# Second layer-norm statistics gathered in one block after the projections, with finer waits ahead of the expert matmuls

## The edit

`emit_cs`, `emit_s2b` and `emitRows2` are replaced by `emitC`, which runs behind the eight rounds: eight casts into `hbf`, which wait for the last q matmul, since that reads `hbf`; the sums of the casts into `ps_q`; eight squares from `hbf` into `tbf`, and their sums into `ps_q`; then the same row arithmetic. The next chunk's `emitS1`, which writes `ps_q` too, waits for the copy of the mean out of it. In `emitE1` of the later chunks each of the first uses of the four PSUM banks waits for the output sum that read that bank, where the first one waited for all.

```diff
-        def emit_rows(K, key, eps_add, key_m=None, pq=None):
+        def emit_rows(K, key, eps_add, key_m=None):
...
-                    tensor.wait_ge(s_dve.h, ck[c - 1]["attn"][KC - 2])
+                    tensor.wait_ge(s_dve.h, ck[c - 1]["mm_s2b_rdm"])
...
-                if j >= 4:
-                    emit_cs(c, j - 4)
-                if j >= 5:
-                    emit_s2b(c, j - 5)
             emit_q(c, KC - 2)
-            emit_cs(c, KC - 4)
             emit_q(c, KC - 1)
-            emit_cs(c, KC - 3)
-            emit_s2b(c, KC - 5)
-            emit_cs(c, KC - 2)
-            emit_s2b(c, KC - 4)
-            emit_cs(c, KC - 1)
-            for k in range(KC - 3, KC):
-                emit_s2b(c, k)
...
+        def emitC(c):
+            K = ck[c]
+            init(K, "cast")
+
+            for j in range(KC):
+                def _cast(scalar, j=j):
+                    scalar.wait_ge(s_gp.h, K["x2"][j])
+                    if j == 0:
+                        scalar.wait_ge(s_mm.h, K["mm_q"][KC - 1])
+                    ii = scalar.activation(hbf[:, j, :], x2buf(c)[:, j, :], AF.Copy)
+                    s_act.inc(ii)
+                on("scalar", _cast)
+                rec_i(K["cast"], j, s_act)
...
+            def _s1(tensor):
+                tensor.wait_ge(s_dve.h, K["attn"][KC - 1])
+                for k in range(KC):
+                    tensor.wait_ge(s_act.h, K["cast"][k])
+                    ii = tensor.matmul(ps_q[0:1, 0, :], statc[:], hbf[:, k, :],
+                                       start=(k == 0), stop=(k == KC - 1))
...
+            def _sq(scalar):
+                for k in range(KC):
+                    scalar.wait_ge(s_mm.h, K["mm_s1bk"][k])
+                    ii = scalar.activation(tbf[:, k, :], hbf[:, k, :], AF.Square)
...
+            def _s2(tensor):
+                for k in range(KC):
+                    tensor.wait_ge(s_act.h, K["sq2"][k])
+                    ii = tensor.matmul(ps_q[0:1, 1, :], statc[:], tbf[:, k, :],
+                                       start=(k == 0), stop=(k == KC - 1))
...
+            emit_rows(K, "mm_s2b", eps_add=1e-5, key_m="mm_s1b")
             emit_preload(AF.Exp)
...
                     if e == 0:
                         if c > 0:
-                            tensor.wait_ge(s_dve.h, ck[c - 1]["out"][E - 1])
+                            tensor.wait_ge(s_dve.h, ck[c - 1]["out"][4])
+                    if e == 1 and c > 0:
+                        tensor.wait_ge(s_dve.h, ck[c - 1]["out"][5])
...
+                    if e == 4 and c > 0:
+                        tensor.wait_ge(s_dve.h, ck[c - 1]["out"][6])
+                    if e == 5 and c > 0:
+                        tensor.wait_ge(s_dve.h, ck[c - 1]["out"][E - 1])
...
-                emitRows2(c)
+                emitC(c)
```

More of the change, by code:

```diff
@@ L213, in emit_preload @@
             on("scalar", _pl)
-        def emit_rows(K, key, eps_add, key_m=None, pq=None):
-            if pq is None:
-                pq = ps_q
+        def emit_rows(K, key, eps_add, key_m=None):
             def _rows(vector):
                 vector.wait_ge(s_mm.h, K[key_m or key])
-                s_dve.inc(vector.tensor_copy(row(R_M), pq[0:1, 0, :]))
+                s_dve.inc(vector.tensor_copy(row(R_M), ps_q[0:1, 0, :]))
                 rec(K, key + "_rdm", s_dve)
@@ L228, in _rows @@
                 s_dve.inc(vector.scalar_tensor_tensor(row(R_S2), row(R_T0), -1.0,
-                                                      pq[0:1, 1, :], ALU.mult,
+                                                      ps_q[0:1, 1, :], ALU.mult,
                                                       ALU.add))
@@ L525, in emit_q @@
                 rec_i(K["x2"], j, s_gp)
-        def emit_cs(c, k):
+        def emitC(c):
             K = ck[c]
[L529 to L545, removed]
-            on("tensor", _s1)
[L547 to L554, removed]
-            on("scalar", _sq)
-            rec_i(K["sq2"], k, s_act)
@@ new lines, in emitC @@
+            init(K, "mm_s1bk")
+            init(K, "sq2")
+            def _s1(tensor):
[4 more added lines that the diff above has]
+                                       start=(k == 0), stop=(k == KC - 1))
+                    s_mm.inc(ii)
+                    rec_i(K["mm_s1bk"], k, s_mm)
+            on("tensor", _s1)
@@ new lines, in emitC @@
+            rec(K, "mm_s1b", s_mm)
+            def _sq(scalar):
+                for k in range(KC):
+                    scalar.wait_ge(s_mm.h, K["mm_s1bk"][k])
+                    ii = scalar.activation(tbf[:, k, :], hbf[:, k, :], AF.Square)
+                    s_act.inc(ii)
+                    rec_i(K["sq2"], k, s_act)
+            on("scalar", _sq)
+            def _s2(tensor):
[3 more added lines that the diff above has]
+                                       start=(k == 0), stop=(k == KC - 1))
@@ L565, in _s2 @@
                 s_mm.inc(ii)
             on("tensor", _s2)
[L567 to L572, removed]
+            rec(K, "mm_s2b", s_mm)
+            emit_rows(K, "mm_s2b", eps_add=1e-5, key_m="mm_s1b")
             emit_preload(AF.Exp)
```

## The program it belongs to

```python
# x: (8, 2048, 1024), float32
h = layernorm(x); h = rmsnorm(h) * gamma          # 1024 features
q, kv, a = split(h @ w_qkva.T, 3); a = sigmoid(a)
y = scan over tokens: y[t] = a[t] * y[t-1] + kv[t]
x = x + q * y
h = layernorm(x)                                  # the "second" layer norm
gate = softmax(h @ Wg + bg)                       # 8 experts
x = x + sum_e gate[e] * (relu(h @ W1[e] + b1[e]) @ W2[e] + b2[e])
```

## The kernel as it stood

| | before |
|---|---|
| time, median of 2 runs | 535.35 us (534.7 to 536.0) |
| the profiled execution's own time | 535.66 us |
| its span on the slowest core, core 1 | 534.1 us |
| spans of the eight cores | 513.6 to 534.1 us |
| mean granted TensorE clock of the cores | 0.857 to 0.886 |
| TensorE busy | 413.3 us, 77% of the span |
| VectorE, ScalarE, GpSimd busy | 237.0, 117.1, 102.0 us |
| reciprocal of a row of 512 (L238) | 8 times, mean 3341 ns |

### Profiler output for the unedited kernel

How to read it: one execution, slowest core, us unless ns; L and a number is a source line. 1 busy time by engine, 2 the same in 40 slices (tenths; PEclk the granted TensorE clock), 3 DMA queues, 4 the chain that set the end, 5 groups by cost and what they waited for, 6 DMA issues and landing times.

```text
span 534.1 us, 4751 instructions; the slowest of 8 cores (513.6 to 534.1 us)
## 1 busy us (share of the span) xinstructions
PE 413.3 (77%) x1540; PEld 148.5 (28%) x1540; DVE 237.0 (44%) x356; ACT 117.1 (22%) x179; POOL 102.0 (19%) x76
## 2 busy tenths in 40 slices
PE   1335499814779999859879999859889998797894
PEld 0001143201222443213322443213323443232231
DVE  0454434242556434427366343526465434674221
ACT  2110013520124123310123124310223134302200
POOL 5000011301900021306300012209100122050000
PEclk9855799955597999776997999868989999889887
DMA  7999993082000000270300000540400000004004
GB/s 119 222 169 157 164 165 50 2 196 40 0 0 2 0 1 1 88 149 1 123 35 1 1 0 2 150 85 1 157 0 2 0 1 1 0 1 157 2 0 157
DMA packets 18231, 32.06 MB, mean 60 GB/s; under 512 B 656, under 2 KB 4752, under 8 KB 18208
## 3 DMA queue, kind: packets, MB, share of 16 engines
q0 software_dynamic: 9584, 14.98, 18.1%
q1 hardware_dynamic: 8624, 16.79, 9.4%
HBM read 38.35 MB, written 8.39 MB: 88 GB/s over the span
## 4 chain that ended last, share of the span: by engine, by line
PE 63%; DMA 16%; DVE 10%; issue 4%; ACT 2%; another core or an unknown queue 2%; POOL 1%; DVEq 0%; ACTq 0%; POOLq 0%
PE ps_kv L418 11%; PE ps_a L437 10%; PE ps_q L498 9%; DMA xbf<-xT 9%; PE ps_kv L733 8%; DMA wq_bf<-wqT 8%; PE ps_a L838 7%; PE ps_kv L838 4%; PE ps_a L733 3%; DVE rows L238 3%; PE ps_q L291 2%; PE ps_rep L543 1%; PE ps_a L642 1%; PE ps_rep L582 1%
## 5 line engine op out<-in xcount | busy, mean ns | idle before, releaser
L521 POOL TENSOR_TENSOR x_sb<-x_sb,y_sb 128x512 f32<-128x512 f32 x32 | 40.5, 1265 | 291.6 <-DVE y_sb L509 291.6
L418 PE MATMUL ps_kv<-hbf,wq_bf 128*128 128x512 bf16 x256 | 68.4, 397 | 18.4 <-DVE hbf L885 9.7
L437 PE MATMUL ps_a<-hbf,wq_bf 128*128 128x512 bf16 x256 | 62.4, 388 | 5.3 <-DVE wq_bf L199 5.3
L460 DVE TENSOR_TENSOR_SCAN y_sb<-asig,carry,ps_kv 128x512 f32<-128x512 f32 x24 | 30.7, 1280 | 67.6 <-ACT asig L449 67.6
L498 PE MATMUL ps_q<-hbf,wq_bf 128*128 128x512 bf16 x256 | 60.6, 379 | 0.0
L733 PE MATMUL ps_kv<-hbf,w_bf 128*128 128x512 bf16 x192 | 48.3, 405 | 3.2 <-DVE x_sb L852 3.2
L449 ACT ACTIVATE asig<-ps_a 128x512 f32<-128x512 f32 x32 | 19.1, 597 | 142.5 <-PE ps_a L437 142.5
L291 PE MATMUL ps_q<-xbf,statc 128*1 128x512 bf16 x32 | 14.4, 624 | 41.3 <-DMA xbf<-xT 41.3
L418 PEld LDWEIGHTS ps_kv<-hbf,wq_bf 128*128 128x128 bf16 x256 | 24.6, 100 | 59.0 <-issue 37.0
L838 PE MATMUL ps_a<-h1g,w_bf 128*128 128x512 bf16 x128 | 36.6, 437 | 0.0
L437 PEld LDWEIGHTS ps_a<-hbf,wq_bf 128*128 128x128 bf16 x256 | 25.2, 100 | 37.0 <-issue 8.7
(11 more groups left out here) (84 smaller groups left out, 400.3 us busy)
## 6 DMA issues: line engine op xcount, KB each, us to landing
x_sb<-xT SPq DMA_DIRECT2D x4, 2048.0 KB, 13.5
outT<-x_sb SPq DMA_DIRECT2D x4, 2048.0 KB, 6.6
wq_bf<-wqT POOLq DMA_DIRECT2D x3, 2048.0 KB, 41.4
xbf<-xT POOLq DMA_DIRECT2D x3, 1024.0 KB, 15.8
w_bf<-w1p POOLq DMA_DIRECT2D x1, 2048.0 KB, 65.7
w_bf<-w2p POOLq DMA_DIRECT2D x1, 2048.0 KB, 76.8
xbf<-xT POOLq DMA_DIRECT2D x2, 512.0 KB, 11.6
wg_bf<-wgp POOLq DMA_DIRECT2D x1, 256.0 KB, 76.4
```

Source lines behind the costliest of these rows:

```text
L418: ii = tensor.matmul(ps_kv[:, j % 2, :], wq_bf[:, k, (8 + j) * 128:(9 + j) * 128], hbf[:, k, :], start=(k == 0), stop=(k == KC - 1))
L437: ii = tensor.matmul(ps_a[:, j % 2, :], wq_bf[:, k, (16 + j) * 128:(17 + j) * 128], hbf[:, k, :], start=(k == 0), stop=(k == KC - 1))
L460: s_dve.inc(vector.tensor_tensor_scan(y_sb[:, j, :], asig[:, j % 2, :], ps_kv[:, j % 2, :], init, ALU.mult, ALU.add))
L521: ii = gpsimd.tensor_tensor(x2buf(c)[:, j, :], x_sb[:, j, :], y_sb[:, j, :], ALU.add)
```

## Expected

TensorE was taken to bound the eight rounds, followed by waits for the next transfer, or for the statistics in the last chunk. Terms 11.7 - 1.4 - 1.6 + 3.1 = 11.8 us saved gave 523.5 us, between 517 and 531.

## Timing with the edit

The edit saved 3.5% of the run time.

The changed kernel takes 516.69 us (median of 11 runs) where the kernel before takes 535.99 us (median of 10 runs beside them). The ratio is 0.965, with a 95% interval of 0.9625 to 0.9676: 18.8 us less, between 17.4 and 20.1. Both medians include executions in which one die ran at a lower clock and the time was some per cent longer; the ratios, and all times, ranges and means of executions given further down, leave these out. The forecast was 523.5 us, 11.8 us less, between 517 and 531: the measured median lies 0.3 us beyond the lower end of that range.

What follows compares the result with a forecast made beforehand.

Steps and rivals of the forecast that it cites:

- each chunk's rounds: Eight rounds: without the small matmuls inside, the second chunk's rounds end near 214.3 us in place of 218.3, 3.9 us earlier.
- Hidden under the transfer: First three chunks: the next x2 transfer starts earlier and mostly covers the statistics; 11.7 us gained if it takes as long.
- the length of the block: Behind the last q block: casts and squares 10 us, then about 6 us of row arithmetic, 16.5 us in all.
- the last chunk, where nothing hides it: Last chunk: spreading starts at about 466.5 us instead of 464.92, a loss of 1.6 us.
- the pair of second expert matmuls: Behind the sums, probably half at 1.2 GHz, ending about 17 us behind the last q block; charged 0.4 and 1.0 us.
- The finer waits: Before the first expert block: TensorE no longer stands 1.0 us for the last output sum, three times, 3.1 us saved.
- might run at 2.4 GHz: Next chunk's sums, with the pair directly ahead: some may run at 2.4 GHz; not counted.

## Looking back

### Why the prediction was right in its mechanism and too small

**Main cause.** Inside the rounds TensorE, which works in program order, stood behind the small statistics matmuls and their waits for ScalarE. With the statistics in a block behind the rounds, each chunk's rounds shrink from 46.4 to 42.5 us on every core, four times about 4.0 us. The forecast had 3.9 us for it. With this alone, and the old wait ahead of the expert matmuls, the kernel took 522.7 us. Of the 4.0 us about 1.4 are TensorE's own time, an estimate from a kernel in which six of the eight sums ahead of the last q block were cut to 32 tokens (the rounds fell by 1.06 us); the rest are waits and breaks, the largest a 1.2 us wait for a cast behind a table load.

**Hidden under the transfer: right, with room left.** The forecast kept the 4 us in the first three chunks, as the next chunk's transfer is issued earlier and still hides the block. From the last q block to the spreading the mean core took 22.0, 21.4 and 18.9 us before and 22.3, 21.7 and 18.4 after. But the transfer was not a condition: with it cut to one eighth in both kernels, the change still brought 14.2 us (507.23 to 493.02, one execution each). There the block took 1.4 to 2.9 us more a chunk than what stood in its place, and 3.6 us on cores where nothing waited for the transfer in either kernel: still less than the 4.0 us that the rounds gain.

**The step that was mis-sized: the length of the block.** The forecast put casts and squares at 10 us, from the durations of single ones, and with the row arithmetic 16.5 us to the spreading. Eight of a kind in a row took 4.26 and 4.25 us, one every 0.52 us; they were done 8.5 us and the spreading began 14.8 us behind the last q block. So the last chunk, where nothing hides it, gains 1.1 us from its rounds to the spreading (58.3 to 57.2) in place of losing 1.6. With its statistics put back into the rounds, this chunk took 58.3 us. The 16.5 us alone would make a loss of 0.9 us; the other 0.7 us come from the pair of second expert matmuls, which the forecast had run half at 1.2 GHz and end about 17 us behind the last q block. For the same pair it charged 1.4 us in the second and third chunks. The pair ran at 2.4 GHz, 1.90 us for eight, and ended 13.3 us behind the last q block on every core, 2.1 to 6.5 us before the transfer landed. With these two terms as measured, the forecast's sum is 15.9 us in place of 11.8: they are 4.1 us of the 7.0 that were missing.

**The finer waits.** The forecast said 3.1 us. In the traces of the changed kernel and of the one with the old wait they are worth 3.0 us on the mean core: 3.8 us up to the first expert blocks, of which 0.8 are given back behind.

**The clock and the slowest core.** The forecast named but didn't count that `emitS1`, with the pair directly ahead of it, might run at 2.4 GHz. On the mean core it took 3.1 us before and 2.2 us after in the third chunk, 0.9 us less; in the first two it stayed at the lower level (3.3 to 3.5 us). The metric is the slowest core, and which core that is depends on the clock as well. The profiled executions differ by 15.1 us on the mean core and 19.5 on the slowest, but the one of the kernel before had a short mean core (523.9 us). Over 14 executions before (mean core 523.7 to 528.6 us) and 9 after (508.0 to 511.4), the mean core went from 526.3 to 509.3 us, 17.0 us less, and the slowest from 534.0 to 514.9, 19.1 us less. So 1.1 us are left on the mean core beyond the mended sum of 15.9, and 2.1 us because the slowest core lay 7.6 us above the mean before and 5.5 after. The mean granted clock rose from 0.871 to 0.889 over the same executions. In the profiled ones the slowest core took the way from spreading to the next chunk in 50.5 and 50.4 us in the second and third chunks before, where its luckier neighbours took 46.3 and 46.2; after, the slowest took 48.4 and 46.0. Here is the way from spreading to the first expert block in the third chunk, the kernel before on its slowest core, then the changed kernel on its own (stretch, us, busy time and count by engine, granted clock, DMA):

```profile
356.40:378.50 22.10, 20.12 (x68) 6.78 (x67) 14.79 (x19) 0.68 (x1) 14.50 (x7) 0.81 0.00 1
```

```profile
342.20:360.10 17.90, 16.28 (x68) 6.12 (x68) 14.00 (x18) 0.68 (x1) 14.51 (x7) 1.00 0.00 1
```

The same 68 matmuls are busy for 20.12 us at a mean granted clock of 0.81 and for 16.28 us at 1.00. On cores of the kernel before with a clock near 1.00 the stretch took 19.1 us, so of the 4.2 us here 3.0 go with the clock and 1.2 with the finer waits. That the order of work behind the rounds moves the clock was shown: with the pair of expert matmuls ahead of the statistics in place of behind them the mean clock fell from 0.889 to 0.871 and the kernel took 522.23 us. That this order is also what raised the clock from the kernel before to the changed one is argued, not shown: of the 3.2 us beyond the mended sum, about 0.9 are the third chunk's `emitS1`, and the cause of the rest stays open.

### What to carry to other kernels

On an engine that works in program order, a cheap instruction that depends on another engine costs its wait too: eight small sums with about 1.4 us of work cost 4 us of the rounds here. Gathering them behind the main work paid even where nothing hid them, by 1.1 us in the last chunk. Cost a row of equal ScalarE instructions by their spacing when they run back to back (0.52 us here), not by the recorded duration of single ones (0.61). On a metric of the slowest core, ask also which core is slowest and at what clock, and compare mean cores over several executions, not over one of each kernel.

### What the runs showed of the hardware that was not expected

Recorded ScalarE durations overlap: casts of 128x512, recorded with 0.61 us single or in a row, start 0.52 us apart when eight follow each other.

The same stretch on cores that do the same work falls into groups by clock: from spreading to the next chunk in the third chunk 46.0 to 46.3 us on five cores before, 47.9 on one, 50.4 and 50.5 on two. Two levels are granted, 1.2 and 2.4 GHz (0.50 and 1.00 in the rows above), and a stretch with idle time ahead of it can start at the lower: in the changed kernel, after 2.1 to 3.6 us of idle time in the third chunk, five of eight cores ran `emitS1` at 2.4 GHz (1.8 us); with the pair moved ahead, after 11.3 to 14.0 us, none did throughout. The Trainium skill, Perfetto Trace Analysis, section "Matmul Optimizations", says that the matmul engine scales its power with its utilization and that matmuls should run back to back in batches; the kernel with the pair ahead of the statistics agrees as far as the place of the idle time goes, with the clock at 0.871 in place of 0.889.

Executions of one kernel differ more on the mean core than some of the effects here: the mean span of the kernel before went from 523.7 to 528.6 us over 14 executions, and in the one that was profiled it was 523.9.
